# Scan of a bidirectional Mamba layer: a new order of TensorE's and ScalarE's programs within a unit

## The diff under test

STEPS gets new slots. b by time (for the diagonals of the reverse drive) is projected into partitions 64 to 127 of the bank in the same use as b and c, which comes first in the unit, and ScalarE empties both there. The slots of the sums, of the softplus parts, of the reverse decays, of delta times u and of u times D move, half steps put a use before or after the drive of a slot, and the DMA queue's order follows. F_BY_POOL changes from ((1, 5), (1, 4, 7)) to ((0,), (5,)). Left out below are the hunks of the kernel's prologue, which do the same for the first units.

```diff
@@ -44,7 +44,7 @@
 SLOTS = F_OPS + R_OPS
 WINDOW = 64
 IMAGE_ROW = (2 * WINDOW - 1) * NS
-F_BY_POOL = ((1, 5), (1, 4, 7))
+F_BY_POOL = ((0,), (5,))
 PLACES, DRIVE_RING, F_RING, R_RING = 3, 3, 4, 6
 DRIVE_AHEAD = 2
 
@@ -98,21 +98,29 @@
         self.taken = 2 if kind == "ds" else 1
 
 
-STEPS = [Step("bt", REV, 1, 0, 1), Step("ds", FWD, 1, 1, 2), Step("ds", REV, 1, 3, 4),
-         Step("tr", REV, 1, 7, 7), Step("bc", 0, 1, 7, 8),
-         Step("x", FWD, 2, 8, 9), Step("x", REV, 2, 8, 9), Step("z", 0, 1, 9, 10),
-         Step("dt", FWD, 2, 10, 11), Step("dt", REV, 2, 11, 12), Step("out", 0, -1, 13, 14)]
-SOFTPLUS = ((13, 0), (14, 1), (15, 2), (15, 3))
-DU = {FWD: 3, REV: 6}
-GATE, UD = 5, 7
-R_DECAYS = {0: (4, 5), 1: (6, 7), 2: (8,), 3: (9, 10, 11), 4: (12,), 5: (13, 14, 15)}
-R_DECAYS_NEXT = {12: (0,), 13: (1, 2), 15: (3,)}
-F_SUMS = {6: 0, 8: 1, 12: 2}
-F_SUM_LAST, R_SUM_LAST, R_SUM = 2, 3, 10
-
-
-FIRST_USES, FIRST_TAKEN = 14, 17
+STEPS = [Step("bc", 0, 1, 0, 1),
+         Step("ds", FWD, 1, 2, 3),
+         Step("ds", REV, 1, 4.3, 6.5),
+         Step("tr", REV, 1, 5.3, 7.5),
+         Step("x", FWD, 2, 6, 8),
+         Step("x", REV, 2, 7.3, 10),
+         Step("z", 0, 1, 10, 10.5),
+         Step("dt", FWD, 2, 11, 12),
+         Step("dt", REV, 2, 11.6, 12.5),
+         Step("out", 0, -1, 14, 13)]
+SOFTPLUS = ((12, 0), (12, 1), (14, 2), (14, 3))
+DU = {FWD: 4, REV: 6}
+GATE, UD = 5, 5
+R_DECAYS = {1: (4, 5, 6, 7), 2: (8, 9, 10, 11), 3: (12, 13, 14), 6: (15,)}
+R_DECAYS_NEXT = {12: (0,), 13: (1, 2), 14: (3,)}
+F_SUMS = {4: 0, 10: 1, 14: 2}
+F_SUM_LAST, R_SUM_LAST, R_SUM = 2, 1, 10
+
+
+FIRST_USES, FIRST_TAKEN = 13, 16
 USES, TAKEN = len(STEPS), sum(s.taken for s in STEPS)
+AFTER_DT = min(2, len(STEPS) - 1 - [s.kind for s in STEPS].index("z"))
+AFTER_Z = sum(s.taken for s in STEPS[[s.kind for s in STEPS].index("z") + 1:])
 
 
 def plan(h, nxt):
@@ -177,7 +185,7 @@
         gated = sb("gated", [P, HALF])
         zeros = sb("zeros", [P, 2 * USEQS])
 
-        b_cols = sb("b_cols", [P, 4, NS])
+        b_cols = sb("b_cols", [P, 8, NS])[64:128, :, :]
         du_cols = [sb(f"du_cols{h}", [P, 4, DI]) for h in range(2)]
         b_diag = sb("b_diag", [P, 2, 2, WINDOW * NS])
         delta_f = sb("delta_f", [P, ROW, HALF])
...
@@ -335,8 +343,8 @@
 
                 image = spill["image"][h]
                 dst = bass.AP(image.tensor, image.offset + (WINDOW - 1) * NS,
-                              [[IMAGE_ROW, P], [P * IMAGE_ROW, 4], [1, NS]])
-                sp.dma_start(dst, b_cols[:, :, :]).then_inc(s_bt, 16)
+                              [[IMAGE_ROW, WINDOW], [WINDOW * IMAGE_ROW, 8], [1, NS]])
+                sp.dma_start(dst, b_cols).then_inc(s_bt, 16)
 
             def load_diag(h, pair, r):
 
@@ -373,15 +381,15 @@
             def load_delta(h, j):
                 sp.dma_start(delta_f[:, j, :], channels(spill["delta"][h], j)).then_inc(s_delta[j], 16)
 
-            def load_delta_r(h):
+            def load_delta_r(h, gs):
                 dram = spill["delta"][h]
-                for g in range(4):
+                for g in gs:
                     src = bass.AP(dram.tensor, dram.offset + HALF,
                                   [[WIDE, 32], [32 * WIDE, ROW], [1, HALF]])
                     sp.dma_start(delta_r[32 * g:32 * g + 32, :, :], src).then_inc(s_delta_r, 16)
 
-            def load_du(h):
-                for j in range(ROW):
+            def load_du(h, js):
+                for j in js:
                     sp.dma_start(du_f[h][:, j, :], channels(spill["du"][h], j)).then_inc(s_du[h][j], 16)
 
             def load_b(h, m):
...
@@ -451,8 +458,10 @@
 
                         store(i - 1, h, rows[0][2], prev)
                     if w_next is not None:
-                        sp.wait_ge(s_evac, taken["bt", REV])
+                        sp.wait_ge(s_evac, taken["bc", 0])
                         store_b_cols(1 - h)
+                        for d in range(2):
+                            store_bc(1 - h, d)
                     at_least(sp, s_ysum, ROW * U)
                     load_c(h, 3)
 
@@ -460,25 +469,23 @@
                     load_c_r(h, 1)
                     if w_next2 is not None:
 
-                        sp.wait_ge(s_proj, FIRST_USES + USES * U - 2)
+                        sp.wait_ge(s_proj, FIRST_USES + USES * U - AFTER_DT)
                         load_x(i + 1, h)
                     if w_next is not None:
                         store_delta(1 - h, taken["ds", REV])
+
                         sp.wait_ge(s_spill, 32 * (U + 2))
-                        load_du(1 - h)
+                        load_du(1 - h, (0, 1))
+                        sp.wait_ge(s_bt, 16 * (U + 2))
+                        load_du(1 - h, (2, 3))
+                        sp.wait_ge(s_drive_r, R_OPS * U + 4)
+                        for r in range(2):
+                            load_diag(1 - h, 0, r)
                         sp.wait_ge(s_decay_r, ROW * U + 4)
-                        load_delta_r(1 - h)
-                        sp.wait_ge(s_evac, taken["bc", 0])
-                        store_bc(1 - h, FWD)
-
-                        sp.wait_ge(s_drive_r, R_OPS * U + 4)
-                        store_bc(1 - h, REV)
-                        sp.wait_ge(s_bt, 16 * (U + 2))
-                        load_diag(1 - h, 0, 0)
-
+                        load_delta_r(1 - h, (0, 1))
+                        sp.wait_ge(s_bc, 32 * (U + 2))
+                        load_delta_r(1 - h, (2, 3))
                         sp.wait_ge(s_drive, F_OPS * U + 4)
-                        load_diag(1 - h, 0, 1)
-                        sp.wait_ge(s_bc, 32 * (U + 2))
                         for m in range(2):
                             load_b(1 - h, m)
                         sp.wait_ge(s_read_r, R_OPS * U + 4)
@@ -537,16 +544,12 @@
                     mm = nc.tensor.matmul(p_bank[32 * d:32 * d + 32, :], xp_t[s][:, DTR:DTR + 2 * NS],
                                           u[:, px(d)], start=True, stop=True,
                                           tile_position=(0, 32 * d), skip_group_check=True)
-                mm.then_inc(s_proj, 1)
-
-            def project_b_cols(u, s):
-
-                for k in range(4):
-                    for r in range(2):
-                        mm = nc.tensor.matmul(p_bank[WINDOW * r:WINDOW * r + WINDOW, NS * k:NS * k + NS],
-                                              columns_of(u, k // 2, k % 2, r), xp_t[s][:, DTR:DTR + NS],
-                                              start=True, stop=True, tile_position=(0, WINDOW * r),
-                                              skip_group_check=True)
+
+                for k in range(8):
+                    mm = nc.tensor.matmul(p_bank[64:128, NS * k:NS * k + NS],
+                                          columns_of(u, k // 4, k // 2 % 2, k % 2), xp_t[s][:, DTR:DTR + NS],
+                                          start=True, stop=True, tile_position=(0, 64),
+                                          skip_group_check=True)
                 mm.then_inc(s_proj, 1)
 
             def turn_du():
...
@@ -672,8 +673,6 @@
                 pe.wait_ge(s_evac, before)
                 if s.kind == "dt":
                     project_dt(u[h], s.d, w_next2)
-                elif s.kind == "bt":
-                    project_b_cols(u[1 - h], w_next)
                 elif s.kind == "tr":
                     turn_du()
                 elif s.kind == "bc":
@@ -699,19 +698,22 @@
                     taken = {(s.kind, s.d): after for s, _, _, after in rows}
                     before = (i, 0, turn) if h == 1 else (i - 1, 1, (turn - 1) % PLACES)
                     for n in range(SLOTS):
+                        for s, _, free, _ in rows:
+                            if s.pe == n:
+                                fill(s, free, U, i, h, prev, w_prev, w_next, w_next2)
                         if n % 2 == 1 and n < SLOTS - 1:
                             make_drive(U, i, h, turn, n // 2 + 1)
                         elif n % 2 == 1 and w_next is not None:
                             pe.wait_ge(s_evac, taken["tr", REV])
                             make_drive(U + 1, i + h, 1 - h, (turn + h) % PLACES, 0)
+                        for s, _, free, _ in rows:
+                            if s.pe == n + 0.3:
+                                fill(s, free, U, i, h, prev, w_prev, w_next, w_next2)
                         if not (prev is None and h == 0):
                             if n == F_SUM_LAST:
                                 sum_row(U - 1, before[0], before[1], 3)
                             if n == R_SUM_LAST:
                                 sum_r(U - 1, before[1], before[2], 1)
-                        for s, _, free, _ in rows:
-                            if s.pe == n and s.kind != "x" and n <= UD:
-                                fill(s, free, U, i, h, prev, w_prev, w_next, w_next2)
                         if n in F_SUMS:
```

(45 more changed lines are left out.)

## The program it belongs to

```python
def mamba(seq, p):
    xz = jnp.einsum('blc,ec->ble', seq, in_w)
    x, z = (xz[..., :di], xz[..., di:])
    x = silu(causal_conv(x, conv_w, conv_b))
    xdbl = jnp.einsum('bld,ed->ble', x, xp_w)
    dt, Bm, Cm = xdbl[..., :dtr], xdbl[..., dtr:dtr + D_STATE], xdbl[..., dtr + D_STATE:]
    delta = jax.nn.softplus(jnp.einsum('blr,dr->bld', dt, dt_w) + dt_b)
    A = -jnp.exp(A_log)
    y = selective_scan(x, delta, A, Bm, Cm, Dp)      # h = exp(d*A)*h + d*u*B ; y = sum h*C, + u*D
    y = y * silu(z)
    return jnp.einsum('bld,cd->blc', y, out_w)

def run_bidir(seq, p):
    f = mamba(seq, p)
    r = jnp.flip(mamba(jnp.flip(seq, 1), p), 1)
    return 0.5 * (f + r)
```

## Where the time went without the edit

| | before |
|---|---|
| median of 3 runs | 29929.27 us (29915.32 to 29944.76) |
| the profiled execution | 29910.84 us, span 29909.1 us |
| mean granted TensorE clock | 0.846 |
| VectorE busy | 23050.5 us (77%) |
| TensorE busy | 22903.4 us (77%) |
| GpSimd busy | 22074.4 us (74%) |
| ScalarE busy | 18565.6 us (62%) |
| DMA | q1 at 69.7% of 16 engines, 178 GB/s of HBM traffic |
| reverse scans (L962) | 4096, eight in a unit |

### Profiler output for the unedited kernel

How to read it: one execution, slowest core, us unless ns; L and a number is a source line. 1 busy time by engine, 2 the same in 40 slices (tenths; PEclk the granted TensorE clock), 3 DMA queues, 4 the chain that set the end, 5 groups by cost and what they waited for, 6 DMA issues and landing times. The chain is left out here.

```text
span 29909.1 us, 622801 instructions
## 1 busy us (share of the span) xinstructions
PE 22903.4 (77%) x234810; PEld 9276.7 (31%) x234810; DVE 23050.5 (77%) x13097; ACT 18565.6 (62%) x31333; POOL 22074.4 (74%) x9476
## 2 busy tenths in 40 slices
PE   7787777777777777777777777777777777777563
PEld 3333333333333333333333333333333333333121
DVE  7888888888888888888888888878888888888431
ACT  6666666666666666666666666666666666666232
POOL 7778778777777777778778777877778777878100
PEclk8888888888888888888888888888888888888786
DMA  6767666766667667766677766667767777766867
GB/s 183 182 178 182 180 181 182 182 181 179 180 180 182 180 178 180 182 178 181 180 181 182 183 182 178 182 179 183 183 180 182 180 180 182 183 179 181 172 142 176
DMA packets 3359273, 5370.32 MB, mean 180 GB/s; under 512 B 615538, under 2 KB 1568642, under 8 KB 3344402
## 3 DMA queue, kind: packets, MB, share of 16 engines
q1 hardware_dynamic: 3355912, 5326.52, 69.7%
HBM read 4644.95 MB, written 679.71 MB: 178 GB/s over the span
## 5 line engine op out<-in xcount | busy, mean ns | idle before, releaser
L1047 POOL TENSOR_TENSOR read_r<-read_r,c_r 128x1024 f32<-128x1024 f32 x4096 | 9669.1, 2361 | 4595.3 <-DVE read_r L962 4563.8
L962 DVE TENSOR_TENSOR_SCAN read_r<-decay_r,place 128x1024 f32<-128x1024 f32 x4096 | 9331.0, 2278 | 2599.1 <-PE place L602 2495.5
L1029 POOL TENSOR_TENSOR drive<-du_f,b_f 128x1024 f32<-128x1024 f32 x4096 | 9669.9, 2361 | 1110.0 <-DMA b_f<-bc_spread 1109.3
L952 DVE TENSOR_TENSOR_SCAN place<-place,drive 128x1024 f32<-128x1024 f32 x2816 | 6425.7, 2282 | 780.4 <-ACT place L804 705.6
L804 ACT ACTIVATE place<-delta_f,a_neg 128x508 f32<-128x508 f32 x8192 | 5333.4, 681 | 930.2 <-DMA delta_f<-delta_spread 927.1
L815 ACT ACTIVATE decay_r<-delta_r,a_neg 128x508 f32<-128x508 f32 x8192 | 5306.3, 710 | 1.3 <-DMA delta_r<-delta_spread 1.3
L602 PE MATMUL place<-b_diag,du_cols 64*32 64x256 f32 x131072 | 5134.3, 427 | 8.6 <-issue 8.5
L971 DVE TENSOR_TENSOR read_f<-place,c_f 128x1024 f32<-128x1024 f32 x2816 | 3442.8, 1223 | 292.5 <-DVE place L952 0.5
L592 PE MATMUL place<-b_diag,du_cols 128*32 128x16 f32 x8192 | 963.5, 194 | 2697.1 <-DVE read_f L971 2594.7
L1037 POOL TENSOR_TENSOR read_f<-read_f,c_f 128x1024 f32<-128x1024 f32 x1280 | 3011.5, 2353 | 0.6 <-DVE read_f L952 0.6
L952 DVE TENSOR_TENSOR_SCAN read_f<-place,drive 128x1024 f32<-128x1024 f32 x1280 | 2900.2, 2266 | 26.3 <-ACT place L804 26.0
(11 more groups left out here) (122 smaller groups left out, 24255.1 us busy)
## 6 DMA issues: line engine op xcount, KB each, us to landing
b_diag<-b_image SPq DMA_DIRECT2D x2048, 512.0 KB, 9.4
du_f<-du_spread SPq DMA_DIRECT2D x2048, 256.0 KB, 3.9
delta_r<-delta_spread SPq DMA_DIRECT2D x2048, 256.0 KB, 6.6
delta_f<-delta_spread SPq DMA_DIRECT2D x2048, 256.0 KB, 6.3
b_f<-bc_spread SPq DMA_DIRECT2D x2048, 256.0 KB, 6.4
c_f<-bc_spread SPq DMA_DIRECT2D x2048, 256.0 KB, 6.0
c_r<-bc_spread SPq DMA_DIRECT2D x4096, 128.0 KB, 4.2
delta_spread<-e_one SPq DMA_DIRECT2D x512, 512.0 KB, 2.9
```

What stands on the lines that cost most here:

```text
L952: nc.vector.tensor_tensor_scan(out, place[place_of(turn, h, 2 * f)][:, :], drive[:, drive_slot(turn, h, f), :], 0.0, ALU.mult, ALU.add).th ...
L962: nc.vector.tensor_tensor_scan(read_r[:, r_slot(turn, h, r), :][:, ::-1], r_decay(r), place[place_of(turn, h, 2 * r + 1)][:, ::-1], 0.0, A ...
L1029: nc.gpsimd.tensor_tensor(by_two(drive[:, drive_slot(turn, h, f), :]), du_f[h][:, jj(f), :], two(b_f[:, m, :]), ALU.mult).then_inc(s_drive, 1)
L1047: nc.gpsimd.tensor_tensor(slot, slot, c.rearrange("p m (s t) -> p s m t", s=2), ALU.mult).then_inc(s_read_r, 1)
```

## A guess before measuring

VectorE was taken to bound the scan stage. Per unit, -3.6 - 2.1 + 1.8 = -3.9 us at best, -3.4 after new waits; times 512 units, -1740 us, giving 28190 us, range 27600 to 29100.

## On the chip

Faster: a run takes 4.5% less time than it did.

| | before | after |
|---|---|---|
| median | 29936.65 us (29915.32 to 29944.76) | 28571.5 us (28548.56 to 28593.07) |
| ratio | | 0.9545, 95% interval 0.9528 to 0.9561 |
| span of the profiled execution | 29909.1 us | 28581.4 us |
| mean granted TensorE clock | 0.846 | 0.867 |
| VectorE busy | 23050.5 us (77%) | 23786.8 us (83%) |

A forecast was written before the change was run, and what follows sets the result against it.

The forecast's parts named there:

- VectorE's 9 us of idle time a unit: Scan stage: VectorE bounds it, busy about 45 of 54.2 us a unit and idle some 9, mostly at three waits.
- the wait before du: VectorE before the du products: later du, earlier b and c, and merged bank uses cut it from 3.1 to 1 us.
- The wait of 5.8 us before the sixth reverse scan: Two back-to-back convolutions of x delay the sixth reverse drive; splitting them cuts it from 5.1 to about 1.5 us a unit.
- The reads moved from GpSimd to VectorE: 1.5 reads a unit at 1223 ns each add 1.8 us to VectorE's time.
- The wait for the late delta load: VectorE before the forward scans, 1.5 us a unit: the late delta load behind it largely stays.
- its wait for b_f: GpSimd waiting for b_f: the earlier b ends this wait; no size given.
- -3.4 us: Forecast net change for each of 512 scan units, after some of the best-case -3.9 us returns as new waits.
- instead of 5.7: Forecast gain a unit from the waits before the reverse scans, -3.6 us, and before du, -2.1 us.
- instead of 0.5: New waits at tight places, such as the fifth drive, turn -3.9 us a unit at best into -3.4.

## Review

### Why the prediction was right

28190 us were predicted and 28571.5 measured, in the range. The direction held; the sum behind it was right in part.

**That VectorE's 9 us of idle time a unit were the place to gain.** Right. Its busy time rose by 736 us and the kernel became 1365 us faster. The waits of VectorE for TensorE's projections went away, before the reverse scans (5.1 us a unit to 0.0) and before du (3.1 to 0.0), and 3.8 us came back before the forward scans. Main cause of the outcome: the wait before du. It stood in the first part of a unit, from the first forward scan to the store of du, and that part fell from 23.4 to 20.8 us: -3.0 us of wait, +0.6 for the half read a unit that moved into it, and 0.2 that stays open. The second part, from the store to the next unit's first forward scan, stayed at 30.8 and 30.7 us: the 5.1 us of wait that went away in it were made up for by 3.8 us of new wait at its end and 1.2 us of reads. This is the account of the two traces; putting single parts of the change back costs at most 1.0%, as told below.

**The wait of 5.8 us before the sixth reverse scan, put down to the two convolutions of x.** It was to fall from 5.1 to 1.5 us a unit and fell to nothing, but not for the reason given. With both convolutions put back to where they were, back to back before that drive, no such wait returned and the time was 28647.9 us against 28571.5. What the trace shows is a drive made late by all that stood ahead of the convolutions: the turning of du, b and c, u times D and a sum, 9.5 us between one drive and the start of the first convolution, 2.6 of them because TensorE's granted clock was 0.50 for most of it. With b and c moved to the start of the unit and the turn one drive earlier, the convolutions start 1.0 us after a drive in that run. Which of these moves is enough by itself wasn't run. With the merged bank use and the new DMA order but the old slots the longest such wait was still 3.6 us; that kernel took 31906.8 us, as it also ran the reverse delta sums ahead of the last unit's reverse sum, and VectorE waited 2.8 us a unit for that one.

**The wait before du, from 3.1 to 1 us.** Right in direction, gone altogether. Moving the forward du product one slot later in the kernel before took two thirds of this wait away, but only 395 us of time, as the sums and the forward scans then waited more. Putting the delta sums and du back in the kernel after made it 1.0% slower and brought only 0.4 us of the wait back. So the slot is a part of the cause. The other part that the traces show is TensorE's clock. In the kernel before the four forward sums of delta ran at 12057.5 us with the granted clock at 0.50 (1.2 GHz), behind waits of 1.7 and 2.0 us before the engine's last two drives, and took 6.2 us. In the kernel after they ran at 12039.9 us at 1.00 (2.4 GHz), behind a drive and a sum, and took 3.7. On average over the units of 10000 to 15000 us they took 5.9 us at a clock of 0.62 before and 3.8 us at 0.99 after, and began 7.0 and 8.5 us after the unit's first forward scan. So they end 0.7 us earlier, and the scan that now stands ahead of du gives the other 2.3 of the 3.0 us. By an estimate from these numbers, at the clock of before they would end 1.5 us later instead, and some 2.2 us of the wait would be left. In the run with du alone one slot later they took 5.9 us as before, and 1.0 us of the wait was left.

**The reads moved from GpSimd to VectorE cost 1.8 us a unit.** As a price in time this term was wrong. They are 1.8 us of work and no time: done alone in the kernel before, the move took 29951.4 us against 29952.9, and undone in the kernel after it gave 28672.3 us, not faster. Both times VectorE's waits changed by about as much as its work, the other way.

**The wait for the late delta load largely stays.** This is the step that failed: it grew from 1.6 to 5.4 us a unit and took back 3.8 of the 8.1 us that the two other waits released. The prediction took VectorE's idle time as a sum of independent waits. But the second part of a unit is set by some 6 MB of loads, at 231 to 271 GB/s where the 16 engines are busy all of the time, and a wait that VectorE loses beside them returns at their end. For the kernel after this is shown: with the delta load put ahead of other loads the kernel took 27141.2 us, with 0.94 MB of loads left out 26362.9, and with 0.5 MB of b moved before the store and 1 MB of diagonals into the gap behind it 26154.4 us. The second part fell from 30.7 to 27.9, 26.4 and 26.3 us in them, and the first changed by 0.3 us at most. That the same loads set it in the kernel before is read from its trace alone: the engines were busy all of the time there too (share 1.06, 262 GB/s from 12084 to 12104 us), and the forward scans at its end waited for delta_f. The same step failed for GpSimd: the earlier b was to end its wait for b_f, and over the whole kernel this wait grew from 1109 to 2520 us, as b_f waits in the same queue. It cost nothing by itself.

Two misses of opposite sign nearly cancelled, and that is luck: the two waits gave 8.1 us a unit instead of 5.7, and 3.8 us instead of 0.5 came back. So -3.4 us came near the measured -2.7.

### What to carry to other kernels

Before adding up an engine's waits, mark on its timeline where the DMA engines are full: waits inside such a stretch aren't savings but slack, and the same holds for work moved there; here, by the two traces, 5.1 us of wait inside it gave nothing, and 3.0 us outside it gave the whole gain. Look at what can be issued before the stretch or in the gap while a store completes, and put the load that the next stage needs first ahead of the others; here that gave another 2417 us where the change of the engines' programs gave 1365. When a late instruction is blamed on the one just ahead of it, look back over the whole queue since the last one of its kind: here the convolutions were blamed, and the drive was late by the 9.5 us ahead of them.

### What the runs showed of the hardware

The time to landing of a load is mostly its place in the queue: the same 256 KB of delta_f took a median of 6.4 us in the kernel before, 12.8 after, and 8.4 in the kernel after with 0.94 MB fewer ahead of it. The Trainium skill's page "DMA: Bandwidth & Descriptors", under "Queues, rings and completion order", says that each engine takes a ring's descriptors in order; by that, the load issued last starts last, and these times and the gain from reordering agree.

TensorE's granted clock falls within a unit. In stretches of 3 us of the kernel before it is 0.50 from 12051 us on, behind an idle piece of 1.7 us at 12047 us with more of them to follow, and 1.00 again from 12063 us; in the kernel after it falls in 5.8 us without a matmul (from 12030 us) and is 1.00 again from 12040 us:

```profile
12051.00:12054.00 3.00, 1.04 (x16) 0.50 1.03 152
12054.00:12057.00 3.00, 2.18 (x34) 0.50 0.83 195
12057.00:12060.00 3.00, 2.48 (x3) 0.50 0.22 44
12060.00:12063.00 3.00, 3.00 (x5) 0.59 0.00 0
12063.00:12066.00 3.00, 3.00 (x52) 1.00 0.00 0
```

```profile
12031.00:12034.00 3.00, 0.00 (x0) 0.62 1.07 365
12034.00:12037.00 3.00, 1.56 (x34) 0.50 1.09 219
12037.00:12040.00 3.00, 3.00 (x49) 0.75 0.87 189
12040.00:12043.00 3.00, 3.00 (x8) 1.00 0.15 36
```

(TensorE's busy time by stretch in the kernel before, then in the one after: length, busy us, clock, DMA share, GB/s.) The Trainium skill's page "TensorE: Matmul & The Clock Gate", under "HAM oscillation — how this bites in real kernels", describes such a case: a wait for DMA lets the clock fall, and the work behind it starts at the low level. The kernel after agrees: its idle 5.8 us end with a forward scan that had waited for delta_f, and the drive behind them runs at 0.50. In it a drive and a reverse sum, 4.4 us, take up the low level before the delta sums; in the kernel before the delta sums themselves ran in it. Of the forward delta sums of 10000 to 15000 us all 93 groups had a mean clock under 0.75 before, and 1 of 97 after.
